# GpSimd's sum and difference of a rope product as two steps of the order

**Trace summary.** How to read it: one execution, slowest core, us unless ns; L and a number is a source line. 1 busy time by engine, 2 the same in 40 slices (tenths; PEclk the granted TensorE clock), 3 DMA queues, 4 the chain that set the end, 5 groups by cost and what they waited for, 6 DMA issues and landing times. The chain is left out here.

```text
span 2119.1 us, 43239 instructions
## 1 busy us (share of the span) xinstructions
PE 1776.8 (84%) x11825; PEld 1089.8 (51%) x11826; DVE 1370.3 (65%) x3462; ACT 795.9 (38%) x1667; POOL 708.0 (33%) x714
## 2 busy tenths in 40 slices
PE   5899898998989999899898998966999999999300
PEld 3455454454545445455454554533788788878200
DVE  5766767667666676666766667642666566656477
ACT  2433334333343333433334333331444444444200
POOL 4322322223232232322322223210555555555200
PEclk8999999999989899899998999976999999999755
DMA  7163361534506246063361633576555555555399
GB/s 144 54 118 52 90 107 33 110 49 92 102 32 116 43 93 107 30 118 50 90 104 32 114 50 91 100 194 176 172 171 172 156 154 169 165 159 174 127 345 323
DMA packets 171117, 253.08 MB, mean 119 GB/s; under 512 B 24757, under 2 KB 120894, under 8 KB 171072
## 3 DMA queue, kind: packets, MB, share of 16 engines
q1 hardware_dynamic: 123136, 164.14, 36.6%
q0 software_dynamic: 26112, 67.42, 8.9%
q10 hardware_dynamic: 21824, 20.98, 3.2%
HBM read 112.54 MB, written 92.70 MB: 97 GB/s over the span
## 5 line engine op out<-in xcount | busy, mean ns | idle before, releaser
L741 DVE TENSOR_REDUCE neg<-ps_u 128x2 f32<-128x768 f32 (+3 forms) x384 | 391.1, 1042 | 234.3 <-PE ps_u L994 142.2
L526 POOL DMA_INDIRECT values<-we_gu,slot x256 | 249.5, 974 | 402.6 <-ACT we_gu L598 199.2
L1261 POOL DMA_INDIRECT y_dram<-yb_all,xg x288 | 283.0, 983 | 237.0 <-issue 163.4
L988 PE MATMUL ps_u<-k_st,q_st 48*128 48x128 f32 (+3 forms) x1024 | 190.3, 416 | 100.9 <-ACT probs L618 58.6
L972 PE MATMUL ps_g<-we_gu 128*128 128x512 f32 x512 | 271.6, 662 | 0.0
L516 POOL TENSOR_TENSOR we_gu<-we_d,we_gu 128x512 fp32r<-128x512 f32 x64 | 81.8, 1278 | 442.8 <-ACT we_gu L566 442.8
L618 ACT ACTIVATE probs<-ps_u 128x1024 f32<-128x1024 f32 x160 | 159.9, 1021 | 176.8 <-PE ps_u L1035 176.8
L618 ACT ACTIVATE we_d<-ps_u 128x1024 f32<-128x1024 f32 x160 | 160.6, 1021 | 155.7 <-PE ps_u L1035 146.1
L1021 PE MATMUL ps_u<-q_st,k_st 50*128 50x512 f32 (+3 forms) x1024 | 170.8, 397 | 49.4 <-DVE neg L741 42.5
L988 PEld LDWEIGHTS ps_u<-k_st,q_st 48*128 48x128 f32 x1024 | 93.7, 200 | 228.5 <-DVE neg L741 64.7
L1021 PEld LDWEIGHTS ps_u<-q_st,k_st 50*128 50x128 f32 x1024 | 90.6, 206 | 194.2 <-issue 97.4
(11 more groups left out here) (174 smaller groups left out, 2875.6 us busy)
## 6 DMA issues: line engine op xcount, KB each, us to landing
xg<-values SPq DMA_DIRECT2D x288, 129.0 KB
ys<-y_dram SPq DMA_DIRECT2D x64, 512.0 KB, 5.5
q_st<-we_gu SPq DMA_DIRECT2D x192, 128.0 KB, 4.4
k_st<-we_gu SPq DMA_DIRECT2D x192, 128.0 KB, 6.8
we_gu<-x SPq DMA_DIRECT2D x16, 512.0 KB
xres<-x SPq DMA_DIRECT2D x16, 512.0 KB
sum_dram<-osum SPq DMA_DIRECT2D x16, 512.0 KB
we_gu<-wgu_e ACTq DMA_DIRECT2D x16, 512.0 KB, 6.2
```

What stands on the lines that cost most here:

```text
L526: pool.indirect_dma_start(values[:, :], bass.IndirectOffsetOnAxis(ap=slot[:, k:k + 1], axis=0), xs[:, t % 2, j, :], None).then_inc(scatter ...
L741: nc.vector.tensor_reduce(neg[:, g % 2, i, :, k0:k0 + nk], ps[:, :, 0:nk * n].rearrange("p a (k n) -> p a k n", n=n), AX.X, ALU.max, negat ...
L988: nc.tensor.matmul(ps[:, a, k * n:(k + 1) * n], q_st[rows, h, i * P:(i + 1) * P], k_st[rows, h, 0:n], start=(k == 0), stop=False, skip_gro ...
L1261: pool.indirect_dma_start(y_dram[:, :], bass.IndirectOffsetOnAxis(ap=ent[k][:, 0:1], axis=0), yb[k][:, :], None, bounds_check=TOKENS * TOP ...
```

**Timings so far.**

- time, median of 3 runs: 2112.18 us (2110.86 to 2122.4)
- profiled execution: 2120.88 us, span 2119.1 us
- TensorE (PE) busy: 1776.8 us, 84%
- VectorE (DVE) busy: 1370.3 us, 65%
- ScalarE (ACT) busy: 795.9 us, 38%
- GpSimd (POOL) busy: 708.0 us, 33%
- mean granted TensorE clock: 0.902

**Computes.**

```python
xn = _layernorm(x, axis=-1)
q, k = _rope(q, k)      # q * cos + rotate_half(q) * sin, and the same for k
scores = jnp.einsum('bqhd,bkhd->bhqk', q, k) * scale
x = x + _L0_attn_ref(xn, Wq, Wk, Wv, Wo) + _L0_ffn_ref(xn, ...)
```

**Modification.** GpSimd's handler for the step "qk" did the sum and then the difference. Now "qk" does the sum alone, and a handler for the step "part0" does the difference. ScalarE's copy is the step "part0" too. In ORDER the first "part0" moves ahead of the third "qk", and the second from the second score group to a place ahead of the fourth "qk". The order of all other steps stays.

```diff
-    ("s1", 2, 5), ("qk", 1), ("s2", 1, 0), ("s1", 3, 0), ("qk", 2), ("part0", 0), ("s2", 1, 1), ("negsplit", 2),
-    ("s2", 1, 2), ("av", 0, 1), ("av", 0, 2), ("part0", 1), ("s2", 1, 3), ("s1", 3, 1), ("vr", 1), ("negT", 2),
...
-    ("s2", 2, 3), ("av", 1, 2), ("av", 1, 3), ("s2", 2, 4), ("route",), ("avT", 1), ("qk", 3), ("s2", 3, 0),
+    ("s1", 2, 5), ("qk", 1), ("s2", 1, 0), ("s1", 3, 0), ("part0", 0), ("qk", 2), ("s2", 1, 1), ("negsplit", 2),
+    ("s2", 1, 2), ("av", 0, 1), ("av", 0, 2), ("s2", 1, 3), ("s1", 3, 1), ("vr", 1), ("negT", 2), ("s1", 3, 2),
...
+    ("av", 1, 2), ("av", 1, 3), ("s2", 2, 4), ("route",), ("avT", 1), ("part0", 1), ("qk", 3), ("s2", 3, 0),
...
                 pool.tensor_tensor(rq[:, j % 2, :], rp1[:, j % 2, :], rp2[:, j % 2, :], ALU.add).then_inc(summed, 1)
+
+            def part1(nb, step, env):
+
+                j = step[1]
+                hold(pool, passed_pool)
                 if not env[3]:
                     pool.wait_ge(stacked[j // 2], 16 * STACK_DMAS * nb)
                 pool.wait_ge(part0_ready, NCH * nb + j + 1)
...
-            run(pool, {"loaded": loaded, "qk": qkv, "scat": scatter})
+            run(pool, {"loaded": loaded, "qk": qkv, "part0": part1, "scat": scatter})
```

**Estimate beforehand.** The prediction took a chain through GpSimd, ScalarE and TensorE as the bound where the change acts; 2.2 us idle plus 4.9 us clock, 7.1 us a batch, 15 times, took 106 us off 2112.18: about 2006 us, range 1980 to 2060.

**After the run.** The edit saved 4.6% of the run time.

| | before | after |
|---|---|---|
| time, median | 2111.92 us (8 runs) | 2018.03 us (8 runs, 2011.09 to 2018.99) |
| ratio to before | 1 | 0.9542, 95% interval 0.9524 to 0.956 |
| span of the profiled execution | 2119.1 us | 2018.3 us |
| TensorE (PE) busy | 1776.8 us, 84% | 1734.5 us, 86% |
| mean granted TensorE clock | 0.902 | 0.925 |

The change made the kernel 4.6% faster. The body lengths come from the first addition of a batch's output: it starts at 124.2 us in the first body and at 1356.6 in the fifteenth of the trace before, (1356.6 - 124.2) / 14 = 88.0, and at 117.8 and 1254.2 after, 81.2. So the whole gain lies in the loop: 15 x 6.8 = 102 us, against 100.8 us between the two spans.

A forecast was written before the change was run, and what follows sets the result against it.

The forecast's parts named there:

- ScalarE stands at the second copy, so the 3.91 us idle loses its cause: In each loop body, ScalarE's wait at its second copy holds a PSUM unit; removing it ends TensorE's 3.91 us idle.
- counter-case: Stacking transfers land late, TensorE waits 2 us a batch, VectorE's wait keeps gap and low clock: 2140 us; slower 0.04.
- VectorE's reduce still waits 3.14 us for something else: VectorE's reduce at 438.82 holds the other PSUM unit until 440.04, so only 2.2 us of TensorE's idle counts as gained.
- The term of the clock: Behind TensorE's gap, a short enough rest keeps the clock high; 10 us at 0.51 shrink towards 5.1: 4.9 us more.
- idle term: TensorE's 3.91 us idle in each loop body, of which only 2.2 us was counted as gained.
- The stacking transfers: The later second difference delays the first of them by some 4 us; expected to land before the next batch's first product.

**Why the prediction was right, and where its reason was not.**

**The size.** I forecast 106 us less, 2006 us in 1980 to 2060; 94 us came off, 2018.03 us. Of a loop body, the forecast was 7.1 us, 2.2 of idle time and 4.9 of clock, and the traces have 88.0 - 81.2 = 6.8, of which the clock's part is about 3.2 (below). That the sum came out so near is in part luck: its two terms were off in opposite directions.

**The main cause.** Splitting GpSimd's step lets the scatter of the last token tile (four indirect transfers that GpSimd issues) go out some 5.5 us earlier in the body, under the wait for ScalarE's first copy, and the second sum right behind it. Before, two things met at one place: ScalarE stood at its second copy until that sum was there, and, hidden behind this wait, products of TensorE that ended while the scatter was issued reached their readers late, VectorE's reduce by 2.51 us. TensorE stood idle for 3.91 us, and then, in the body shown, ran 10 us at a granted clock of 0.51. After the change the same reduce starts 0.04 us behind its product, and TensorE has no idle time there. With the split alone and ScalarE's copy at its old place the kernel took 2029.38 us, ratio 0.9569; the whole change has 0.9542.

**The step that failed: "ScalarE stands at the second copy, so the 3.91 us idle loses its cause".** The wait was there (4.46 us a body), it ended last (the exponential behind it ran to 441.57 us, VectorE's late reduce to 440.04), and it went. But moving ScalarE's copy alone, which also takes that wait away, gave 2118.66 us, ratio 0.998: ScalarE and VectorE then started 2.3 and 3.4 us behind the ends of the products that they read. So ScalarE could not have taken its exponential at 435.9 us, as forecast: in the trace before, the semaphore (the counter by which one engine tells the others that it is done) of that exponential's product is recorded at 437.36 us, 1.47 us behind the product's end. Leaving that kernel's copy where it was and moving only the scatter some 18 us later gave 2040.84 us, 0.963. Two causes stood side by side at one place, and the one that I saw hid the other. The forecast's own counter-case, that VectorE's unexplained wait keeps the gap and the low clock, is what the kernel with the copy moved alone shows. Whether ScalarE's wait alone, without the late results, would have cost anything was not tried; every run that moved the scatter took that wait away too.

**The step that I read the wrong way round: "VectorE's reduce still waits 3.14 us for something else".** I took it for a part of the gap that would stay, and counted 2.2 us of 3.91, a number that the prediction does not work out. It was the better sign of the cause: the reduce started 2.51 us behind its product before, 3.41 with ScalarE's copy moved alone, and 0.04 us in all three kernels whose scatter was somewhere else. In the change it was gone, and the whole 3.91 us with it. With the scatter put 4 us later in the kernel before, the late reduce and the low clock moved along, and 1.3% was gained (2090.28 us).

**The term of the clock: 4.9 us a body forecast, 3.2 measured.** The direction held. With the gap of the kernel before filled by four unneeded products the clock stayed at 1.00, all waits remained, and the kernel took 2068.83 us in place of 2116.98: 48 us, 3.2 us a body. The forecast took one body, in which the low clock lasted 10 us, as it did in three others of the trace; the rest leave it earlier (the one that ends at 1005.6 us has 0.86 and 0.71 in two slices of 4 us there, and then 1.00 again), and at full clock three reduces of VectorE run without a pause at the end of this stretch (414.33 to 417.67 us in the trace after), where VectorE waited 1.53 and 1.81 us for TensorE before. The clock's term was too large and the idle term too small, and the two errors nearly cancelled. The Trainium skill (TensorE: Matmul & The Clock Gate, section "HAM oscillation — how this bites in real kernels") says that a wait of TensorE long enough makes the gate fall, and the work behind it starts at the lower clock, each time round a loop. The filled gap agrees: same waits, no idle, 1.00 instead of 0.51.

**The stacking transfers.** I expected these transfers, which lay the parts of q and k in place for the next batch, some 4 us later and still in time. In the trace the second half of the first stack is issued 13.9 us ahead of the next batch's first score product (429.39 and 443.33) in place of 17.8 (460.20 and 477.96), and TensorE starts that product right behind the last one of the batch before. That held.

**What stays open.** How the scatter delays the results was not shown. The trace narrows it to TensorE's side: its signals come late, and the readers start 0.03 us behind the signal (the last section has the numbers). Whether the results themselves are late with their signals, whether the issuing or the moving of the data does it, and why only some of the signals under a scatter are late, no run shows. The loading of code is not it: in the trace before, the two instruction queues move no packet between 206 and 1382 us.

**What to carry to other kernels.**

- A wait that the profile puts down to nothing, or to something remote, and that comes back in every body, is a lead and not noise: look at what else runs in those microseconds, here an indirect transfer of GpSimd, and move that.
- Where one engine's wait holds a buffer, look for a second wait that ends at almost the same time; taking the first away may gain nothing, and only an experiment that does one part alone tells.
- An idle TensorE may cost twice, the gap and the lower clock behind it; products that nobody needs in the gap show how much of it is the clock.

**What the runs showed of the hardware that was not expected.**

The lag between the recorded end of a TensorE product and the start of a free VectorE's reduce of it, the same step of a body in each kernel:

| kernel | scatter's issue, us | product ended | reduce started | lag |
|---|---|---|---|---|
| before | 433.89 to 438.70 | 436.31 | 438.82 | 2.51 |
| ScalarE's copy moved alone | 521.62 to 526.43 | 524.03 | 527.44 | 3.41 |
| gap filled with four products | 505.16 to 509.99 | 507.58 | 510.14 | 2.56 |
| scatter 4 us later | from 516.40 | 515.05 | 515.09 | 0.04 |
| scatter 18 us later | from 513.47 | 497.79 | 497.83 | 0.04 |
| after | 401.52 to 406.34 | 409.90 | 409.94 | 0.04 |

For the kernel before, the lines behind the first row:

```profile
433.89 0.99 POOL L526 DMA_INDIRECT values<-we_gu,slot  x1 [0.16 <-issue]
...
435.97 0.34 PE L994 MATMUL ps_u<-mask_qk,half_id 64*128 64x256 bf16 x4
...
437.73 0.97 POOL L526 DMA_INDIRECT values<-we_gu,slot  x1 [0.30 <-issue]
```

The lag is there only where the product ends during the scatter, but not for every product that does. Under the same scatter of the kernel after (401.52 to 406.34), ScalarE's exponential starts 0.04 us behind its product and VectorE's multiplication 0.06 us behind its own:

```profile
403.67 0.26 PE L1040 MATMUL ps_u<-mask_kq,half_id 64*128 64x64 bf16 x4
...
403.97 1.02 ACT L623 ACTIVATE probs<-ps_u 128x1024 f32<-128x1024 f32 x1 [4.25 <-issue]
...
404.27 1.99 PE L958 MATMUL ps_g<-we_gu 128*128 128x512 f32 x4
...
406.32 0.69 DVE L713 TENSOR_TENSOR we_d<-ps_g,we_gu 128x512 f32<-128x512 f32 x1
```

So the change did more than move a lag to where it is harmless: at the new place this scatter delayed little. What differs there was not tried.

The trace also keeps the times at which the engines' semaphores were raised, which no view of the profile prints. In the kernel with ScalarE's copy moved alone, the signals of the two late products are recorded at 525.92 and 527.41 us, and the exponential and the reduce start 0.03 us behind them. So the lag lies between a product's recorded end, which the profile models, and its signal, and not with the readers. Over the first 1300 us of the trace before, none of the 693 signals of TensorE that belong to products ending away from the scatters is more than 0.05 us late, while 135 of the 289 whose products end during a scatter, or up to 2.5 us behind one, are over 0.3 us late. The signals of VectorE, ScalarE and GpSimd are at most 0.012 us late, during a scatter too. Under the scatter that the change moved, 40 of 53 were late before, by up to 2.1 us, and 13 of 73 after, by at most 0.66 us; the scatters that did not move delay about as many signals as they did (95 before, 89 after).

The data moves on behind the last instruction: in the DMA view of the kernel before, from 425 to 445 us in 40 slices of 0.5 us, bytes move until 440.0, with that instruction over at 438.70.

```profile
GB/s 0 0 0 0 0 12 8 12 0 0 0 0 0 0 0 0 0 0 0 0 58 207 0 215 50 0 264 0 190 74 0 0 0 0 0 0 0 16 12 4
```

The Trainium skill (Perfetto Trace Analysis, section "DMA Instruction — SWDGE (GPSIMD)") says that such an instruction's recorded end is the end of writing descriptors and not that of the transfer; this row agrees.

GpSimd's elementwise work may also meet VectorE's, at one place: in the trace after, VectorE's small cast takes 0.45 us in place of 0.18 and ends at 408.93, with GpSimd's difference ending at 408.89.

```profile
408.48 0.45 DVE L757 CAST neg_p<-neg 128x16 fp32r<-128x16 f32 x1
```

The Trainium skill (GPSIMD Engine Reference, section "Key points") says that GpSimd shares its SBUF interfaces with VectorE, and that VectorE's instructions meet it there in a 2-port perf mode or with two SBUF inputs. The cast has one input, and no row shows which mode it runs in, so the two ends that fall together are a hint and no proof; the late results, which ScalarE has too, are not covered by it.
